# Selective scan and ternary FFN: eight down inputs, X by column quarters, reordered VectorE work

**Profile.** One profiled execution on the slowest core, in us unless ns is written; L12 is line 12 of the kernel. 1 busy time (PEld: TensorE's weight loads), 2 busy tenths in 40 slices (PEclk: granted clock), 3 DMA queues, 4 the chain that ended last, 5 costly groups with the idle time before them and its releaser, 6 DMA issues.

```text
span 5924.1 us, 73190 instructions; the slowest of 8 cores (5889.8 to 5924.1 us)
## 1 busy us (share of the span) xinstructions
PE 4791.8 (81%) x20864; PEld 2069.6 (35%) x20864; DVE 4994.9 (84%) x4486; ACT 3035.1 (51%) x4726; POOL 722.8 (12%) x1339
## 2 busy tenths in 40 slices
PE   1656796777868689989877889998889999888886
PEld 0222332333323233433333334443334444333332
DVE  3637997999979989989998999998888999887860
ACT  2756666888856666767632345663223554222210
POOL 0122121111111111111101001110000000000000
PEclk9878898898989899999988999999999999999998
DMA  9697886787877645566578863235665333665656
GB/s 187 155 225 185 203 211 146 171 172 167 174 157 209 195 129 146 139 154 188 196 209 229 237 198 100 99 103 167 233 217 186 99 99 126 218 227 203 214 200 209
DMA packets 397912, 1048.98 MB, mean 177 GB/s; under 512 B 146224, under 2 KB 146352, under 8 KB 395376
## 3 DMA queue, kind: packets, MB, share of 16 engines
q1 hardware_dynamic: 293072, 685.20, 36.4%
q0 software_dynamic: 104448, 359.09, 27.3%
HBM read 958.25 MB, written 241.57 MB: 203 GB/s over the span
## 4 chain that ended last, share of the span: by engine, by line
PE 41%; DVE 22%; issue 13%; ACT 11%; DMA 8%; SPq 3%; DVEq 1%; POOL 0%; ACTq 0%; POOLq 0%
PE pb L700 16%; DVE h L864 16%; PE pb L717 14%; PE pb L731 6%; ACT dA L963 4%; PE pb L760 3%; SPq L553 2%; PE pb L693 2%; DVE dbx L838 2%; DMA PR<-psp 2%; DVE acc L887 2%; DMA PR<-ysp 2%; ACT W L1011 1%; DMA PR<-wgu 1%; ACT L1054 1%
## 5 line engine op out<-in xcount | busy, mean ns | idle before, releaser
L864 DVE TENSOR_TENSOR_SCAN h<-dA,hcar,dbx 128x512 f32<-128x512 f32 x2048 | 2460.2, 1263 | 3.8 <-ACT dA L963 3.6
L700 PE MATMUL pb<-X,W 128*128 128x512 bf16 x8192 | 1871.8, 389 | 296.0 <-DVE po L901 138.5
L963 ACT ACTIVATE dA<-sin,a_sb 128x512 f32<-128x512 bf16 x2048 | 1306.3, 709 | 8.9 <-DMA sin<-sind 8.5
L850 DVE TENSOR_TENSOR hc<-h,Ct 128x2048 bf16<-128x2048 f32 x512 | 1169.8, 2285 | 148.7 <-PE pb L760 148.5
L700 PEld LDWEIGHTS pb<-X,W 128*128 128x128 fp8e4 x8192 | 811.0, 100 | 1340.5 <-issue 440.2
L693 PE MATMUL pb<-X,W 128*128 128x512 bf16 x3904 | 941.9, 399 | 234.6 <-ACT zs L1027 98.5
L717 PE MATMUL pb<-PR,W 128*128 128x512 bf16 x4096 | 949.2, 392 | 202.0 <-DMA PR<-psp 106.7
L953 ACT ACTIVATE hcar<-h 128x4 f32<-128x4 f32 x512 | 106.7, 208 | 1545.3 <-DVE h L864 1542.9
L717 PEld LDWEIGHTS pb<-PR,W 128*128 128x128 fp8e4 x4096 | 408.9, 100 | 726.9 <-issue 277.3
L693 PEld LDWEIGHTS pb<-X,W 128*128 128x128 bf16 x3904 | 387.8, 102 | 753.2 <-issue 361.0
L838 DVE TENSOR_TENSOR dbx<-dx,Bt 128x2048 bf16<-128x2048 bf16 x512 | 621.4, 1214 | 31.8 <-DMA Ct<-bcd 31.7
(11 more groups left out here) (96 smaller groups left out, 2261.7 us busy)
## 6 DMA issues: line engine op xcount, KB each, us to landing
PR<-psp SPq DMA_DIRECT2D x256, 512.0 KB, 6.7
W<-wgu_s SPq DMA_DIRECT2D x192, 512.0 KB, 4.1
W<-win_b SPq DMA_DIRECT2D x160, 512.0 KB, 6.8
PR<-wgu POOLq DMA_DIRECT2D x128, 512.0 KB, 9.1
W<-wd_s SPq DMA_DIRECT2D x128, 512.0 KB, 4.7
PR<-ysp SPq DMA_DIRECT2D x128, 512.0 KB, 6.8
sin<-sind POOLq DMA_DIRECT2D x128, 384.0 KB, 5.5
W<-wo_b SPq DMA_DIRECT2D x96, 512.0 KB, 4.0
```

Of the source, the lines that this page charges most:

```text
L700: mm = e.matmul(pb[u.banks[g]][:], lhsT=wv8(u)[:, g * 2048 + k * 128:g * 2048 + (k + 1) * 128], rhs=X[:, k, :], start=k == 0, stop=k == KD ...
L850: e.tensor_tensor(hc[:, k % 3, :, :], h[:, k % 2, :, :], Ct[:, 4 * gk:4 * gk + 4, :], ALU.mult).then_inc(hc_ok, 1)
L864: e.tensor_tensor_scan(h[:, q % 2, n, :], dA[:, (q % 2) * 4 + n, :], dbx[:, q % 2, n, :], hcar[:, j, 4 * g + n:4 * g + n + 1], ALU.mult, A ...
L963: e.activation(dA[:, (k % 2) * 4 + n, :], sin[:, t % 3, 0, :], AF.Exp, scale=a_sb[:, t % KDI, 4 * g + n:4 * g + n + 1]).then_inc(exp_ok, 1)
```

**Old kernel.**

- time, median of 3 runs: 5951.86 us (5921.83 to 5989.3)
- the profiled execution: 5925.76 us, span 5924.1 us on the slowest core
- spans of the eight cores: 5889.8 to 5924.1 us
- TensorE matmuls, busy: 4791.8 us (81%), 20864 matmuls
- VectorE, busy: 4994.9 us (84%)
- ScalarE, busy: 3035.1 us (51%)
- GpSimd, busy: 722.8 us (12%)
- chain that ended last: TensorE 41%, VectorE 22%, issue 13%, ScalarE 11%, DMA 8%

**Reference program.**

```python
x  = hidden                      # (8, 2048, 2048), one sequence a core
xn = layernorm(x)
# selective scan, inner width 4096, state 16
xi, z  = split(xn @ in_proj.T)
xi     = silu(causal_conv4(xi) + conv_b)
dt_lo, B, C = split(xi @ x_proj.T)          # 128, 16, 16
delta  = softplus(dt_lo @ dt_proj.T + dt_b)
h_t    = h_{t-1} * exp(delta_t * A) + delta_t * B_t * xi_t
y      = (sum_n(h * C) + D * xi) * silu(z)
# ternary FFN, hidden width 8192
xq     = quantize8(rmsnorm(xn))
p      = silu(xq @ sign(Wg).T) * (xq @ sign(Wu).T)
out    = x + y @ out_proj.T + p @ sign(Wd).T
```

**Modification.** The ring of PR buffers grows from four to eight. The four new ones are the convolution's acc (two), xpre (one) and xc (one), used after the last chunk's convolution. A reload of X goes by quarters of its 2048 columns, each with a semaphore of its own, in place of quarters of the 512 tokens; the first unit that reads X waits for each quarter as it reaches it. The first load at the start keeps its old form. VectorE does a finished group's output adds after the second of the four scans, where they stood ahead of all four. y is taken from PSUM one slot later. The loads of B and C move from GpSimd's queue to SyncE's. The small buffers dl and sg go from two to three.

```diff
-NPR = 4
+NPR = 8
 ...
+                    if 4 <= npr + i < NPR and s < x_last[NC - 1] + 5:
+                        ok = False
                     if npr + i >= NPR and s < pr_slots[npr + i - NPR] + 1:
                         ok = False
 ...
-        y_slot[(t // KDI, t % KDI)] = NPRE + 4 * t + 6
+        y_slot[(t // KDI, t % KDI)] = NPRE + 4 * t + 7
 ...
-        at = pr_unit[pr - NPR][0].slot + 1 if pr >= NPR else stage_slot[-1] + 1
+        at = pr_unit[pr - NPR][0].slot + 1 if pr >= NPR else (stage_slot[-1] if pr < 4 else x_last[NC - 1] + 4) + 1
 ...
+        pr_buf = [PR[:, i, :, :] for i in range(4)]
+        for flat in (accb[:, 0:2048], accb[:, 2048:4096], xpreb[:, 0:2048]):
+            pr_buf.append(flat.rearrange("p (a b) -> p a b", b=T))
+        pr_buf.append(xc[:])
 ...
-            def load_x(src, tok0, i):
-                e.dma_start_transpose(out=X[:, :, i * 128:(i + 1) * 128],
-                                      in_=src[tok0 + i * 128:tok0 + (i + 1) * 128, :]).then_inc(x_ld, 16)
+            def load_x(src, tok0, kq):
+                e.dma_start_transpose(out=X[:, 4 * kq:4 * kq + 4, :],
+                                      in_=src[tok0:tok0 + T, kq * 512:(kq + 1) * 512]).then_inc(x_ld[kq], 16)
 ...
+                if s == x_last[0] + 5:
+                    e.wait_ge(w_done, NE)
+                    for g in range(4):
+                        load_bc(0, g)
+                if q >= 2 and q - 2 < NQ - 128 and ((q - 2) // 4) % KDI == KDI - 1:
+                    k = q - 2
+                    e.wait_ge(hc_ok, k + 1)
+                    load_bc(k // 128 + 1, k % 4)
 ...
+            def wait_x(u, k):
+                if u.xload == 0 and k == 0:
+                    for i in range(4):
+                        e.wait_ge(x_ld[i], 16)
+                elif u.xload and k % 4 == 0:
+                    e.wait_ge(x_ld[k // 4], 16 * (u.xload + 1))
 ...
+                scan(0)
+                scan(1)
                 for u in groups_ended(s - 1):
                     e.wait_ge(w_done, u.seq + 1)
                     for x in range(4):
                         e.wait_ge(ev_ld[x], 16 * (u.g + 1))
                         e.tensor_tensor(ev[:, x, :], pb[u.banks[x]][:], ev[:, x, :], ALU.add).then_inc(eo_ok, 1)
 ...
+                scan(2)
+                scan(3)
-                if q >= 6 and (q - 6) % 4 == 0 and (q - 6) // 4 < NC * KDI:
-                    ty = (q - 6) // 4
+                if q >= 7 and (q - 7) % 4 == 0 and (q - 7) // 4 < NC * KDI:
+                    ty = (q - 7) // 4
 ...
-            def load_bc(c, g):
 ...
-                        if c == 0:
-                            e.wait_ge(w_done, NE)
-                            for g in range(4):
-                                load_bc(0, g)
```

More of the change, by code:

```diff
@@ L356, in build_program @@
         else:
-            at = max(at, NPRE + 4 * (KDI * u.c + 4 * u.part + 3) + 6 + 1)
+            at = max(at, NPRE + 4 * (KDI * u.c + 4 * u.part + 3) + 7 + 1)
         assert at <= u.slot, (pr, u.kind, u.c, u.slot, at)
@@ L392, in build_program @@
         xn_st, xq_st = sems("xn_st", 2), sems("xq_st", 2)
-        x_ld = sem("x_ld")
+        x_ld = sems("x_ld", 4)
         w_hw, w_cast, w_st = sems("w_hw", NW), sems("w_cast", NW), sems("w_st", NW)
@@ L401, in build_program @@
         bc_st = sem("bc_st")
-        xc_st, zs_st, dl_st = sems("xc_st", 4), sems("zs_st", 3), sems("dl_st", 2)
+        xc_st, zs_st, dl_st = sems("xc_st", 4), sems("zs_st", 3), sems("dl_st", 3)
         p_st, y_st = sems("p_st", 3), sems("y_st", 2)
@@ L424, in build_program @@
         W = sb("W", [128, NW * 2048], BF16)
-        PR = sb("PR", [128, NPR, 4, T], BF16)
+        PR = sb("PR", [128, 4, 4, T], BF16)
         dA = sb("dA", [128, 8, T], F32)
@@ L438, in build_program @@
         rl = sb("rl", [128, 2, T], BF16)
-        dl = sb("dl", [128, 2, T], BF16)
-        sg = sb("sg", [128, 2, T], BF16)
+        dl = sb("dl", [128, 3, T], BF16)
+        sg = sb("sg", [128, 3, T], BF16)
         po = sb("po", [128, 3, T], BF16)
@@ L489, in build_program @@
         pieces_pr = [PR[:, i, :, :].rearrange("p a b -> p (a b)") for i in range(4)]
+        accb = acc[:].rearrange("p a b -> p (a b)").bitcast(BF16)
+        xpreb = xpre[:].rearrange("p a b -> p (a b)").bitcast(BF16)
+        pr_buf = [PR[:, i, :, :] for i in range(4)]
+        for flat in (accb[:, 0:2048], accb[:, 2048:4096], xpreb[:, 0:2048]):
+            pr_buf.append(flat.rearrange("p (a b) -> p a b", b=T))
+        pr_buf.append(xc[:])
         ev8 = ev[:].rearrange("p a b -> p (a b)").bitcast(FP8)
@@ L551, in _, with load_x_rows, load_bc @@
         def _(e):
-            def load_x(src, tok0, i):
+            def load_x(src, tok0, kq):
+                e.dma_start_transpose(out=X[:, 4 * kq:4 * kq + 4, :],
+                                      in_=src[tok0:tok0 + T, kq * 512:(kq + 1) * 512]).then_inc(x_ld[kq], 16)
+            def load_x_rows(i):
                 e.dma_start_transpose(out=X[:, :, i * 128:(i + 1) * 128],
-                                      in_=src[tok0 + i * 128:tok0 + (i + 1) * 128, :]).then_inc(x_ld, 16)
+                                      in_=xnd[i * 128:(i + 1) * 128, :]).then_inc(x_ld[i], 16)
+            def load_bc(c, g):
+                e.wait_ge(bc_st, 16 * (c + 1))
+                e.dma_start(out=Bt[:, 4 * g:4 * g + 4, :],
+                            in_=bcd[c, 4 * g:4 * g + 4, :].partition_broadcast(128)).then_inc(bc_ld[g], 16)
+                e.dma_start(out=Ct[:, 4 * g:4 * g + 4, :],
+                            in_=bcd[c, 16 + 4 * g:20 + 4 * g, :].partition_broadcast(128)).then_inc(bc_ld[g], 16)
             def load_tokens(tt):
@@ L581, in _ @@
                     e.wait_ge(xn_st[(tt - 1) % 2], 16 * ((tt - 1) // 2 + 1))
-                    load_x(xnd, 0, tt - 1)
+                    load_x_rows(tt - 1)
                     store_xq(tt - 1)
             e.wait_ge(xn_st[1], 32)
-            load_x(xnd, 0, 3)
+            load_x_rows(3)
             store_xq(3)
@@ L625, in _ @@
                         e.dma_start(out=wv8(u), in_=wd_s[u.i, u.part]).then_inc(w_hw[u.place % NW], 16)
+                q = s - NPRE
+                if s == x_last[0] + 5:
[6 more added lines that the diff above has]
+                    load_bc(k // 128 + 1, k % 4)
                 for u in wx_at[s]:
@@ L645, in _ @@
                         e.wait_ge(stg_ok, n_stage)
+                    if 4 <= pr < NPR:
+                        e.wait_ge(xs_ok, KDI * NC)
+                        e.wait_ge(xp_mm, KDI * NC)
+                        for x in range(4):
+                            e.wait_ge(xc_st[x], 16 * (KDI * NC // 4))
                     if u.kind == "dn":
@@ L650, in _ @@
                             e.wait_ge(p_st[n % 3], 16 * (n // 3 + 1))
-                        e.dma_start(out=PR[:, pr % NPR, :, :], in_=psp[:, u.c, h0:h0 + 4, :]).then_inc(pr_ld[pr % NPR], 16)
+                        e.dma_start(out=pr_buf[pr % NPR], in_=psp[:, u.c, h0:h0 + 4, :]).then_inc(pr_ld[pr % NPR], 16)
                     else:
@@ L655, in _ @@
                             e.wait_ge(y_st[n % 2], 16 * (n // 2 + 1))
-                        e.dma_start(out=PR[:, pr % NPR, :, :],
+                        e.dma_start(out=pr_buf[pr % NPR],
                                     in_=ysp[:, u.c, 4 * u.part:4 * u.part + 4, :]).then_inc(pr_ld[pr % NPR], 16)
@@ L683, in w_tile @@
                 wait_weights(e, u)
-                if u.xload is not None:
-                    e.wait_ge(x_ld, 64 * (u.xload + 1))
+            def wait_x(u, k):
[4 more added lines that the diff above has]
+                    e.wait_ge(x_ld[k // 4], 16 * (u.xload + 1))
             def unit(u):
@@ L692, in unit @@
                     for k in range(KD):
+                        if contents[u.xload][1] is u:
+                            wait_x(u, k)
                         mm = e.matmul(pb[u.banks[0]][:], lhsT=wv(u)[:, k * 128:(k + 1) * 128], rhs=X[:, k, :],
@@ L699, in unit @@
                         for k in range(KD):
+                            if contents[u.xload][1] is u and g == 0:
+                                wait_x(u, k)
                             mm = e.matmul(pb[u.banks[g]][:],
@@ L717, in unit @@
                                 mm = e.matmul(pb[u.banks[x]][:], lhsT=wv8(u)[:, o:o + 128],
-                                              rhs=PR[:, pr % NPR, k, :],
+                                              rhs=pr_buf[pr % NPR][:, k, :],
                                               start=u.head and hf_ == 0 and k == 0,
@@ L730, in unit @@
                             o = (k * 4 + x) * 128
-                            mm = e.matmul(pb[u.banks[x]][:], lhsT=wv(u)[:, o:o + 128], rhs=PR[:, pr % NPR, k, :],
+                            mm = e.matmul(pb[u.banks[x]][:], lhsT=wv(u)[:, o:o + 128], rhs=pr_buf[pr % NPR][:, k, :],
                                           start=u.head and k == 0, stop=u.last and k == 3)
@@ L851, in _, with scan @@
```

(30 more changed lines are left out.)

**Predicted.** It took the kernel's middle as bounded by VectorE and TensorE in lockstep, each waiting for the other's buffers. Terms of 155, 20, 10, 10, 10 and minus 10 summed to about 195 us, cut to 180: 5772 us, 5690 to 5880.

**After the run.** The kernel now needs 3.9% less time.

The changed kernel takes 5726.51 us (median of three executions, 5719.08 to 5727.78), 0.9614 of the time before by the means, 95% interval 0.9525 to 0.9702. Its profiled execution took 5727.78 us, with spans of 5695.6 to 5726.3 us on the eight cores.

A forecast was written before the change was run, and what follows sets the result against it.

The forecast's parts named there:

- the ring's gain: Down stages: eight inputs allow loads two down units earlier; three quarters of TensorE's 209 us PR waits, 155, plus about 20.
- slow restarts: TensorE after a PR stall: first weight loads come every 0.43 us, below full pace; about 20 us to gain.
- The 15 us taken off at the end: Whole kernel: VectorE, busy 84% of the span, takes back some of the gain; sum of about 195 us becomes 180.
- The reason given for the stalls: Down stages: four PR loads issued after the unit before ended; eight inputs allow issue some 15 us earlier, covering a landing.
- VectorE's reordering: VectorE's scans: 10 us from y waits mostly vanishing, 10 us from two scans ahead of the output adds hiding their waits.
- the later last y: VectorE's last y comes a slot later: minus 10 us.
- the y waits: VectorE's 59.5 us of waits for y mostly vanish, yet TensorE sets the pace there: 10 us.
- X by quarters: X reloads: TensorE starts earlier, but the unit still can't end before the last quarter: 10 us.
- The forecast way to a loss: Slower X transposes, weights held up by moved broadcasts, 20 us lost per switch, ring's gain halved: 5990 us; slower 0.05.

**Why the prediction was nearly right.**

**The main cause of the outcome is that TensorE no longer waits for down and out inputs.** It sat idle 209 us for them before and 24 us after (191 and 23 in the mean of the eight cores). The kernel before with the ring of eight and nothing else took 0.9676 of the time; the changed kernel with the ring back at four took 0.9938; the whole change took 0.9614, 5726.5 us against a forecast of 5772 us in a range of 5690 to 5880.

**The size of the ring's gain was right within the noise, in part by luck.** The prediction counted three quarters of the 209 us and 20 us for slow restarts, 175 us. Measured alone the ring gave 3.24%, or 193 us of 5952, with an interval of 155 to 231. In the mean of the eight cores it took these waits from 191 to 21 us, so eight ninths went and not three quarters; but the 209 us were those of the core that waited longest, and the two errors nearly cancel. In the profiled executions the mean span of the cores fell by 175 us while these waits fell by 170, which leaves little for the slow restarts, though executions differ by more than that. The 15 us taken off at the end, for VectorE taking some of the gain back, do not show: VectorE's busy share of the 600 us in the last down stages rose from 79% to 92%, in step with TensorE's.

**The reason given for the stalls was incomplete.** The prediction took a stall in which four input loads are issued only after the unit before has ended as a sign that four buffers are too few. Four buffers with the loads of inputs issued ahead of the weight loads of the same slot ran at 0.9629, as fast as eight; the same kernel in the old order ran at 0.9938. What made the loads late was the order of SyncE's one queue: a weight load waiting for the last unit of a slot stood in front of input loads whose buffers were free. In the trace before, a weight load gets out at 4306.04 us after an 8 us passage of the queue, four input loads follow at 4306.29, two of them for buffers free since 4297.8, and TensorE stalls until 4314.12. Eight buffers leave that order as it is, and TensorE works on through the same 8 us with inputs loaded earlier.

The Trainium skill's page "DMA: Bandwidth & Descriptors", section "Anatomy of one DMA — SWDGE (gpsimd) path", says that the transfer engines do not wait on semaphores and that any such wait happens on the sequencer that issues; it says so of loads that GpSimd issues, and these are SyncE's. Read for SyncE, a wait holds up everything behind it in program order, and the traces agree: four input loads came out together 0.25 us after the weight load, and moving the input loads ahead took the waits from 213 us to 26 (core 0 of both runs).

**VectorE's reordering was put at 20 us, less 10 for the later last y; it is worth nothing that can be measured.** With the output adds ahead of the scans and y in its old slot, the otherwise changed kernel took 5715 to 5729 us, the changed one 5719 to 5728. Its waits for y rose from 17.5 to 40.8 us and its waits for hc fell from 60.6 to 24.2 us. The prediction had said that TensorE sets the pace where the y waits fall, and still gave them credit; with that reading the term should have been zero. Of the 177 us for which the output adds waited for TensorE, 131 fell behind the last scan, where their place among the scans changes nothing.

**X by quarters was put at 10 us.** With quarters of tokens the first down matmul starts at 2949 us in the mean of the cores against 2944 with quarters of columns, and the last unit that reads X at 4893 against 4890, so 2 to 5 us; the whole time of that kernel, 5755.18 us in one execution, can't settle more. The prediction held that a unit still can't end before the last quarter, and most of the waits stayed: after the start TensorE waited 119 us for X before, 111 with quarters of tokens in the changed kernel and 95 with quarters of columns (mean of the eight cores).

**One term was missing.** 19 us are gained before the first down unit (2963 to 2944 us, mean of eight cores), where the ring can't act, and 17 of them are there at the first gate and up matmul (952 to 935 us). The kernel before with the ring alone starts its first down unit at 2963. The third dl and sg buffers are not the source, since with two it starts at 2943, nor is VectorE's order, since with the old one it starts at 2940; the X columns are about a quarter of it. The B and C loads on SyncE's queue remain by elimination, and that is argued, not shown. All parts but the ring were put at 20 us together and measured 0.62% (0.34 to 0.91), 20 to 54 us; that the forecast lies at the edge of this range and not below it is luck, since half of it was VectorE's, and some 14 us of what was measured, 19 less 5 for the columns, come from the missing term.

**The forecast way to a loss did not come.** It needed transposes of column quarters so slow, and weights so held up by the moved B and C loads, that each of seven switches lost 20 us. The transposes landed in 10.1 us (median, from xn) against 7.1 us, and in 5.4 against 5.9 us from xq. The second part came in small: TensorE's waits for dt's weights, loaded on the same queue, rose from 15 to 28 us in the mean of the eight cores, and were 15 us with the ring alone.

**What to carry to other kernels.**

When a consumer starves for input although buffers of that input are free, look at what stands in front of the load in the queue that issues it: a load behind another's wait is as late as that wait. Putting the shallow ring's loads first cost no memory here and gave what four more buffers of 512 KB gave. A shorter wait is a gain only on the engine that sets the pace of that stage; VectorE's waits for y were 17.5 us in its new order and 40.8 us in the old, and the kernel took the same time.

**What was not expected of the hardware.**

Half the ring with another order of issue gave the same time, and its loads landed sooner: 512 KB from psp in 5.1 us (median, core 0), where they took 6.5 us with four buffers in the old order. With eight buffers they took 6.9 us, against 6.7 in the kernel before. So the eight buffers did without faster transfers; how much of the gain of the other order comes from the sooner landing was not separated from the earlier issue. The mean traffic rose from 177 to 183 GB/s with eight buffers and to 184 with four. The shape of a transposing load of X hardly mattered: 512 rows of 512 columns landed in 10.1 us (from xn) and 5.4 us (from xq), 128 rows of 2048 columns in 7.1 and 5.9 us before, and in 7.2 to 10.7 us (from xn, three cores) in the changed kernel with quarters of tokens, so cores differ as much as shapes do.
